# Attention stage: SiLU on ScalarE, routing weights by tanh, both score exponentials close together, no biased steps

## The diff under test

- ScalarE applies `Silu` to the gate product in one instruction, and VectorE's product with 1 + tanh goes away. The gate bank comes free after the SiLU.
- The halving that belonged to the tanh form (`2.0` in the shares) goes away as well. The two routing weights are 0.5 -/+ 0.5 tanh of half the difference of the logits, where before they came from its Exp and a reciprocal.
- No biased steps remain, but for two in the short first iteration.
- The first score exponential moves from step 18 to step 30, the second stays in step 2 of the next iteration. The transposes and the copy that use the first move with it.

```diff
-    BIASED, BIASED_FIRST = (8, 15, 17, 24), (16, 18, 20, 24)
+    BIASED, BIASED_FIRST = (), (16, 20)
...
-    GATED, UP, TANH, MUL, LIFTED, DOWN, SUM = (0, 1), (2, 3), 3, 7, 8, (6, 7), (14, 15)
+    GATED, UP, SILU, LIFTED, DOWN, SUM = (0, 1), (2, 3), 3, 8, (6, 7), (14, 15)
...
-    TURN_S, EARLY_W = KS + 5, 27
-    LAST_TURN, LAST_W, LAST_ATTEND, LAST_ATTENDED = 2, 5, 3, 9
+    EARLY_EXP, TURN_S, EARLY_W = CS - 2, CS - 1, 6
+    LAST_EARLY_W, LAST_TURN, LAST_W, LAST_ATTEND, LAST_ATTENDED = 0, 2, 5, 3, 9
...
-                    nc.vector.tensor_scalar(share[:, 0:2], e2[:, :], 2.0, 2.0, ALU.mult, ALU.add).then_inc(wstep.sem, 1)
-                    dve.wait_ge(wstep.sem, wstep.at(j, 1))
-                    nc.vector.reciprocal(share[:, 0:2], share[:, 0:2]).then_inc(wstep.sem, 1)
-                    dve.wait_ge(wstep.sem, wstep.at(j, 2))
-                    nc.vector.tensor_tensor(share[:, 2:4], share[:, 0:2], e2[:, :], ALU.mult).then_inc(wstep.sem, 1)
-                    dve.wait_ge(wstep.sem, wstep.at(j, 3))
+                    nc.vector.tensor_scalar(share[:, 0:2], e2[:, :], -0.5, 0.5, ALU.mult, ALU.add).then_inc(wstep.sem, 1)
+                    nc.vector.tensor_scalar(share[:, 2:4], e2[:, :], 0.5, 0.5, ALU.mult, ALU.add).then_inc(wstep.sem, 1)
+                    dve.wait_ge(wstep.sem, wstep.at(j, 2))
...
-                for v in begun(j, step, MUL):
-                    dve.wait_ge(th_sb.sem, th_sb.at(j, v + 1))
-                    nc.vector.scalar_tensor_tensor(TH, TH, 1.0, GATE[:, :, :], ALU.add, ALU.mult).then_inc(a1_sb.sem, 1)
                 for v in begun(j, step, LIFTED):
-                    dve.wait_ge(a1_sb.sem, a1_sb.at(j, v + 1))
+                    dve.wait_ge(silu_sb.sem, silu_sb.at(j, v + 1))
...
-                    nc.vector.tensor_tensor(AC(j, v), TH, LIFT[:, :, :], ALU.mult).then_inc(ac_sb.sem, 1)
+                    nc.vector.tensor_tensor(AC(j, v), GS, LIFT[:, :, :], ALU.mult).then_inc(ac_sb.sem, 1)
...
+                    if before is not None and step == (EARLY_W if attention else LAST_EARLY_W):
+                        weights(n - 1, 0)
...
-                        if step == EARLY_W:
-                            weights(n, 0)
...
-                    nc.scalar.activation(e2[:, :], e2[:, :], ACT.Exp).then_inc(e2_sb.sem, 1)
+                    nc.scalar.activation(e2[:, :], e2[:, :], ACT.Tanh, scale=0.5).then_inc(e2_sb.sem, 1)
...
-                    nc.scalar.activation(TH, GATE[:, :, :], ACT.Tanh, scale=0.5).then_inc(th_sb.sem, 1)
+                    nc.scalar.activation(GS, GATE[:, :, :], ACT.Silu).then_inc(silu_sb.sem, 1)
...
-                    if attention and step == KS + 2:
+                    if attention and step == EARLY_EXP:
                         score_exp(n, 0)
...
-                            pe.wait_ge(a1_sb.sem, a1_sb.at(j, v))
+                            pe.wait_ge(silu_sb.sem, silu_sb.at(j, v))
```

More of the change, by code:

```diff
@@ L2517, in attention_and_experts_to_mixture @@
     XMT = XT
-    TH = m.ST[0][:, 0:2, :]
+    GS = m.ST[0][:, 0:2, :]
     AC = lambda j, v: m.t512c[0][:, 0:2, :] if j == LAST and v % 2 else m.ST[1][:, 0:2, :]
@@ L2522, in attention_and_experts_to_mixture @@
     x_ps, x_sb, lg_ps, lg_sb = sig("xt_ps", 1), sig("xt_sb", 1), sig("lg_ps", 1), sig("lg_sb", 1)
-    wstep, e2_in, e2_sb, w_sb = sig("wstep", 4), sig("e2_in", 1), sig("e2_sb", 1), sig("w_sb", 1)
-    gate_ps, up_ps, th_sb, a1_sb, ac_sb = (sig(n, EP) for n in ("gate_ps", "up_ps", "th_sb", "a1_sb", "ac_sb"))
+    wstep, e2_in, e2_sb, w_sb = sig("wstep", 3), sig("e2_in", 1), sig("e2_sb", 1), sig("w_sb", 1)
+    gate_ps, up_ps, silu_sb, ac_sb = (sig(n, EP) for n in ("gate_ps", "up_ps", "silu_sb", "ac_sb"))
     dn, h_sb = sig("dn", EP), sig("h_sb", E)
@@ L2557, in attention_and_experts_to_mixture @@
     batch_gpsimd, batch_vector, batch_scalar, batch_tensor, norm_b, keys_free, products_free, quarters_added = batch_attention(
-        ctx, nc, m, banks_summed=(h_sb.sem, h_sb.at(LAST, E)), banks_gated=(a1_sb.sem, a1_sb.at(LAST, EP)), first_products=products)
+        ctx, nc, m, banks_summed=(h_sb.sem, h_sb.at(LAST, E)), banks_gated=(silu_sb.sem, silu_sb.at(LAST, EP)), first_products=products)
     mixture_sync, mixture_gpsimd, mixture_vector, mixture_scalar, mixture_tensor = capacity_mixture(
@@ L2666, in route @@
                     dve.wait_ge(e2_sb.sem, e2_sb.at(j, 1))
-                    nc.vector.tensor_scalar(share[:, 0:2], e2[:, :], 2.0, 2.0, ALU.mult, ALU.add).then_inc(wstep.sem, 1)
-                    dve.wait_ge(wstep.sem, wstep.at(j, 1))
-                    nc.vector.reciprocal(share[:, 0:2], share[:, 0:2]).then_inc(wstep.sem, 1)
+                    nc.vector.tensor_scalar(share[:, 0:2], e2[:, :], -0.5, 0.5, ALU.mult, ALU.add).then_inc(wstep.sem, 1)
+                    nc.vector.tensor_scalar(share[:, 2:4], e2[:, :], 0.5, 0.5, ALU.mult, ALU.add).then_inc(wstep.sem, 1)
                     dve.wait_ge(wstep.sem, wstep.at(j, 2))
-                    nc.vector.tensor_tensor(share[:, 2:4], share[:, 0:2], e2[:, :], ALU.mult).then_inc(wstep.sem, 1)
-                    dve.wait_ge(wstep.sem, wstep.at(j, 3))
                     dve.wait_ge(top.step.sem, top.step.at(j, top.STEPS))
                     nc.vector.tensor_tensor(top.oh[:, :, :], top.oh[:, :, :], top.over(share[:, :]), ALU.mult).then_inc(wstep.sem, 1)
-                    dve.wait_ge(wstep.sem, wstep.at(j, 4))
+                    dve.wait_ge(wstep.sem, wstep.at(j, 3))
                     nc.vector.tensor_tensor(WT[:, :, :], top.oh[:, 0:2, :], top.oh[:, 2:4, :], ALU.add).then_inc(w_sb.sem, 1)
@@ L2776, in units @@
             def units(j, step):
-                for v in begun(j, step, TANH):
+                for v in begun(j, step, SILU):
                     act.wait_ge(gate_ps.sem, gate_ps.at(j, v + 1))
```

## What the kernel has to compute

```python
k = x @ Wx;  q = x @ Wt                                    # 64 wide
h = tanh(q[:, :, None, :] + k[:, None, :, :] + bt)         # every query with every key
e = exp(einsum('bijq,qo->bij', h, Wa) + ba[0])
v = einsum('bij,bjd->bid', e / (sum(e, -1) + EPS), x)      # added to the residual

logits = flat @ router_w.T
topk_vals, topk_idx = top_k(logits, 2)
topk_w = softmax(topk_vals)                                # the routing weights
g = einsum('sd,edh->esh', flat, w_gate)                    # 8 experts, hidden 256
u = einsum('sd,edh->esh', flat, w_up)
y = einsum('esh,ehd->esd', silu(g) * u, w_down)
out = einsum('esd,se->sd', y, dense_w)                     # added to the residual
```

## Where the time went without the edit

| | |
|---|---|
| time, median of 3 runs | 2143.82 us (2139.68 to 2146.84) |
| profiled execution, own time | 2143.63 us |
| its span in the profile | 2141.7 us |
| busy: TensorE / VectorE / ScalarE / GpSimd | 1803.8 / 1722.7 / 1301.5 / 290.7 us |
| chain that ended last, ScalarE's share | 45% |

### Profiler output for the unedited kernel

The page is one execution under the profiler, slowest core; times in us unless marked ns, Lnnn a source line. Parts: engine busy times, 40 slices in busy tenths (PEclk is TensorE's granted clock), DMA queues, the critical chain, the costliest instruction groups (busy, mean ns, idle before and its releaser), DMA issues.

```text
span 2141.7 us, 31510 instructions
## 1 busy us (share of the span) xinstructions
PE 1803.8 (84%) x11836; PEld 940.8 (44%) x11836; DVE 1722.7 (80%) x4753; ACT 1301.5 (61%) x1371; POOL 290.7 (14%) x344
## 2 busy tenths in 40 slices
PE   6989999799678699999999999999999989765920
PEld 3556656576422143444443444434444564433610
DVE  3677547786787989999999999999999899893632
ACT  1222222332277999999999999999999722011410
POOL 6000012110232100000000000000000000066046
PEclk9898999897798999999999999999999999876965
DMA  5500000000002000000000000000000010022732
GB/s 159 209 1 24 18 18 1 15 1 1 1 1 87 27 1 1 1 1 1 1 1 1 1 1 1 1 1 1 1 1 1 1 79 1 0 74 81 229 92 76
DMA packets 45801, 64.97 MB, mean 30 GB/s; under 512 B 7744, under 2 KB 35921, under 8 KB 44881
## 3 DMA queue, kind: packets, MB, share of 16 engines
q1 hardware_dynamic: 39472, 48.25, 6.8%
q0 software_dynamic: 6176, 14.71, 2.4%
HBM read 37.77 MB, written 23.07 MB: 28 GB/s over the span
## 4 chain that ended last, share of the span: by engine, by line
ACT 45%; PE 8%; POOL 6%; issue 5%; DVE 4%; DMA 0%; POOLq 0%; DVEq 0%
ACT KM L2791 22%; ACT aa_args_and_rf_wgu L2791 11%; ACT KM L2788 5%; POOL queues L2106 3%; POOL KM L2131 3%; ACT ST L2781 2%; ACT aa_args_and_rf_wgu L2788 2%; PE bank L2422 2%; PE bank_pair L1975 1%; ACT t512a L2753 1%; PE bank L2413 1%; PE bank_pair L2434 1%; DVE big L1865 1%; PE bank L2897 1%; PE bank_pair L1984 0%
## 5 line engine op out<-in xcount | busy, mean ns | idle before, releaser
L2791 ACT ACTIVATE KM<-KM 128x2048 f32<-128x2048 f32 x287 | 559.1, 2058 | 0.0
L2607 DVE TENSOR_SCALAR KM<-big 128x512 f32<-128x512 f32 x1148 | 469.6, 486 | 6.2 <-PE bank L2945 5.5
L2945 PE MATMUL bank<-KM,w_a_wa 128*32 128x512 f32 x2640 | 350.8, 606 | 52.1 <-ACT KM L2791 35.4
L205 POOL TENSOR_TENSOR nrstd<-nrstd,minus_half 128x4 f32<-128x4 f32 (+1 forms) x80 | 79.1, 1010 | 1582.7 <-DVE nrstd L182 1582.5
L2791 ACT ACTIVATE aa_args_and_rf_wgu<-aa_args_and_rf_wgu 128x2048 f32<-128x2048 f32 x145 | 290.1, 2057 | 0.0
L2607 DVE TENSOR_SCALAR aa_args_and_rf_wgu<-big 128x512 f32<-128x512 f32 x580 | 238.5, 486 | 5.1 <-PEq L54 3.8
L2945 PE MATMUL bank<-aa_args_and_rf_wgu,w_a_wa 128*32 128x512 f32 x1328 | 178.7, 614 | 26.6 <-ACT aa_args_and_rf_wgu L2791 14.4
L2897 PEld LDWEIGHTS bank<-rf_wd,ST 128*128 128x128 f32 x992 | 120.4, 191 | 98.2 <-issue 85.6
L2916 PE MATMUL bank_pair<-XT,aa_args_and_rf_wgu 128*128 128x256 f32 x512 | 142.9, 403 | 1.0 <-DVE ST L2682 1.0
L2897 PE MATMUL bank<-rf_wd,ST 128*128 128x128 f32 x992 | 142.8, 287 | 0.4 <-DVE h L2697 0.3
L2906 PE MATMUL bank_pair<-XT,aa_args_and_rf_wgu 128*128 128x256 f32 x512 | 141.9, 400 | 0.0
(11 more groups left out here) (449 smaller groups left out, 2952.1 us busy)
## 6 DMA issues: line engine op xcount, KB each, us to landing
queues<-zeros SPq DMA_DIRECT2D x1, 8192.0 KB, 23.9
KM<-queues SPq DMA_DIRECT2D x32, 256.0 KB, 3.8
results<-KM SPq DMA_DIRECT2D x32, 256.0 KB, 3.8
aa_args_and_rf_wgu<-in_w SPq DMA_DIRECT2D x1, 4096.0 KB, 13.7
mf_tv<-in_task_W SPq DMA_DIRECT2D x1, 2048.0 KB, 9.0
la_v<-in_task_W SPq DMA_DIRECT2D x1, 2048.0 KB, 8.8
big<-XN SPq DMA_DIRECT2D x8, 256.0 KB, 2.9
aa_args_and_rf_wgu<-in_wgu SPq DMA_DIRECT2D x1, 2048.0 KB, 8.1
```

Source lines behind the costliest of these rows:

```text
L205: self.nc.gpsimd.tensor_tensor(self.m.nrstd[s][:, 0:self.tiles], self.m.nrstd[s][:, 0:self.tiles], self.m.minus_half[:, 0:self.tiles], ALU ...
L2607: last = nc.vector.tensor_scalar(ARG(n, step)[:, cc, :], KU[:, i * T:(i + 1) * T], q, None, ALU.add)
L2791: last = nc.scalar.activation(ARG(n, step), ARG(n, step), ACT.Tanh)
L2945: last = nc.tensor.matmul(m.bank[g][32 * cc:32 * cc + 32, :], w["a_wa"][:, 30 - 2 * k:62 - 2 * k], ARG(n, step)[:, cc, :], start=k == 0, s ...
```

## Expected

The prediction took ScalarE's work, 65.40 us per iteration, as the time. From 2143.8 us, plus 8 for ScalarE's net gain over sixteen iterations, minus 3 behind the attention, it forecast about 2149 us, range 2138 to 2172.

## Timing with the edit

Change in run time: +1.4%.

The changed kernel took 2175.64 us (median of 4 runs, 2168.23 to 2178.15), the kernel before 2144.94 us beside it: a ratio of 1.0136, interval 1.0117 to 1.0154, so 31 us slower. The forecast was 2149 us with an upper end of 2172.

A forecast was written before the change was run, and what follows sets the result against it.

The forecast's parts named there:

- of it, two table loads: On ScalarE per iteration: one load before the pair of score exponentials, one before the next SiLU, 3.10 us together.
- of it, all else: On ScalarE, four biased steps per iteration become plain ones, 0.65 us less each, 2.60 us per iteration.
- one table load: On ScalarE, a load row of 1.28 us plus a given-up overlap of 0.27 us between instructions.
- VectorE's work, per period: VectorE gains 6.5 us of additions, loses 4.9 us of products and some 0.4 us of small work: about 64.3 us.
- the rest behind it: Behind the attention, the last experts' units lose up to four products on VectorE, given 3 us less.
- What ScalarE does per iteration is therefore the time, as long as the other two stay below it.: Per iteration of 65.40 us, ScalarE is busy for 65.40, VectorE 63.03, TensorE 61.77, so ScalarE sets the pace.
- ScalarE gains 0.50 us per iteration.: Two loads add 3.10 us, plain steps save 2.60 us: net +0.50 us per iteration, about +8 us in sixteen.
- VectorE stops waiting for the Tanh, so its lead should hold.: VectorE's waits for ScalarE's Tanh, 30.3 us of idle in all, end, so it should stay ahead of ScalarE.
- The tables.: On ScalarE, SiLU and Exp need different tables, Tanh is assumed in both: two loads per iteration, 3.10 us.
- Behind the attention ...: After the attention, the last experts' units lose up to four VectorE products, given 3 us less.
- The rival of a VectorE that falls behind: VectorE at 98% busy falls behind, about 1 us per iteration, 2165 us; no chance of its own given.

## Looking back

### Why the prediction was wrong

**The main cause.** The changed kernel is 31 us slower (2175.6 us, ratio 1.0136) because the engines now wait for each other. The forecast put these waits at nothing. In the 14 steady periods (from one routing activation to the next in the attention stage, 914.7 us before) ScalarE's work grew by only 7.1 us, but it now stands idle for 20.7 us where it had no idle time. The last interval behind them, in which no attention steps are left (44.7 us before), is 8.9 us longer. With three instructions moved and all work left in, the kernel takes 2153.3 us (ratio 1.0036), so about 1.0 of the 1.36% goes away by order alone. These three are the routing's Tanh two steps later, the first score exponential with its table load one step earlier, and one copy of the last iteration two steps later.

The two table loads per iteration are why ScalarE's work didn't fall: they take back what the biased steps give. With the loads alone taken away (Tanh in place of SiLU) the kernel takes 2134.4 us, ratio 0.996. That is 1.76% less than with them; this and the 1.0% of the order are each measured from the changed kernel and are not two parts of one sum. The new place of the first exponential is not enough by itself: in the kernel before, with only that moved, the steady periods grew by 2.1 us. The waits inside them came together with the loads and with the additions that VectorE took over.

Step by step, for the 14 steady periods unless said otherwise:

| step of the prediction | predicted | measured |
|---|---|---|
| ScalarE's work, per period | +0.50 us | +0.51 us (busy 914.7 to 921.8 in 14) |
| of it, two table loads | +3.10 us | +2.86 us (busy 881.8 without loads, 921.8 with, in 14) |
| of it, all else | -2.60 us | -2.35 us (busy 914.7 to 881.8 in 14) |
| one table load | 1.55 us | 1.41 us |
| VectorE's work, per period | 64.3 us | 64.6 us (904.5 in 14) |
| ScalarE's waits, per period | 0 | 1.48 us (20.7 in 14) |
| last interval, without attention steps | no change | +8.9 us |
| the rest behind it | -3 us | -3.0 us |

- *"What ScalarE does per iteration is therefore the time, as long as the other two stay below it."* This step failed. The other two did stay below it, at 64.6 and 62.6 us of about 65.8, and ScalarE still stood idle, for 1.48 us per period. That an average below the limit wasn't enough is shown by the moves: the same work in another order has a steady time of 924.0 us instead of 942.5. The reading behind it is argued from the timelines: TensorE has crowded steps around the end of an iteration, VectorE the routing in the middle, ScalarE the loads at the end, and six buffers carry at most six steps of lead from one to the other.
- *ScalarE gains 0.50 us per iteration.* The sum came out at 0.51, by luck: both of its terms were some 0.25 us too large, and the errors cancel. One load was put at 1.55 us and costs 1.41, since the overlap that it gives up is 0.10 us (a Tanh of 1.90 us at a pitch of 1.80) and not 0.27. The 0.27 was read from a recorded duration, and in the trace of before the same Tanh shows 1.94 us at 853 us and 2.17 us at 1691 us, both at a pitch of 1.80 us; the pitch is the cost.
- *VectorE stops waiting for the Tanh, so its lead should hold.* This failed too. The old wait went, but VectorE now fills its buffers while ScalarE loads a table and TensorE stands still, and its additions wait 15.7 us for TensorE; later it is behind, and ScalarE waits 11.5 us for the difference of the logits, which its routing Tanh reads. The loads aren't needed for that second wait: without them it is 13.8 us, with VectorE busy nearly all the time. Moving the routing's Tanh two steps later took this wait away and made the steady periods 8.8 us shorter, while ScalarE's wait for the gate product of the expert units grew by 5.6 us.
- *The tables.* That Tanh shares a table with SiLU and with Exp was assumed, and the trace bears it out: two loads per iteration and no more, none between SiLU and Tanh and none between the exponential and Tanh. The Trainium skill, page "ScalarE: Activation LUTs", section on what a table load costs, gives 1283 ns and a drain of 1380 ns, some 2.66 us per switch. The load row here is 1283 ns as well, but the whole switch costs 1.41 us between full-size activations, so no drain of that size is seen, and the measurement decides. By the page's figure, as an estimate, the first exponential would start 4.46 us after the start of the Tanh in front of the load (1.80 and 2.66); it starts 3.21 us after it.
- *"Behind the attention ..."* The prediction gave 3 us for products that VectorE loses here, and the stretch behind the last interval is 3.0 us shorter. That this is for the reason given isn't shown: with three places moved the same products are gone and the stretch takes 422.7 us, as before (422.8). The last interval in front of it was not looked at. There VectorE's copy of the transposed scores stood first in its list and waited for a transpose that comes last on TensorE. In the kernel before with only the exponential, its transposes and its copy moved, this interval grew from 44.7 to 53.6 us while the steady periods grew by 2.1 us, and the whole kernel took 2157.3 us (ratio 1.0064).
- *The rival of a VectorE that falls behind*, at 1 us per iteration and 2165 us, came nearest, but its 1 us had no working, and it took VectorE's work as the reason. The waits are 1.48 us per period, and the last interval comes on top.

That VectorE had too much work is not the cause in the changed kernel. One biased step per iteration put back took 20.7 us of work from VectorE and left the time where it was (2176.4 us). It is the floor below: without the loads VectorE is busy for 99.3% of the steady periods, and a period is only 0.6 us shorter than before.

Open is what TensorE's lower clock behind its pause of 2.74 us is worth by itself. In the steady periods it came only with the pause and the loads, and moving the exponential a step earlier didn't remove it. It isn't the whole loss: with three places moved the steady granted clock is 0.98 as well, and 18.5 us of the 27.7 lost in the steady periods are back. Nor was SiLU with its loads run with all four biased steps in place, so it isn't measured how much of the steady waits comes from the loads and how much from the additions that VectorE took over.

### What to carry to other kernels

Where three engines are each over 90% busy, a sum of one engine's work gives a lower bound of the time and not the time: write down at which step each engine's list waits for which step of another's, and what a new pause on one engine does to the lead of the next. An operation that stands first in an in-order list is only harmless if its input comes early, also in the short last iteration, where the same step numbers mean other distances in time. Here 40.0 us of table loads cost 36.5 us of steady time, though the engine that loads also had idle time in the same iterations; count the loads against what the new function saves before anything else.

### What the runs showed of the hardware

- A switch of the activation table costs 1.41 us between two large activations: 1283 ns of load, and the overlap of about 0.1 us that two activations otherwise have (a Tanh of 1.90 us at a pitch of 1.80). SiLU on 128x1024 values took 1.0 us, as Tanh did in the same place with the loads taken out (1.0 us). This agrees with the Trainium skill, "ScalarE activation tables: per-element evaluation and per-set limits", the section on what a function is on this engine: the function makes no difference to the instruction's time, a change of set costs one load.
- TensorE's granted clock fell from 1.00 to 0.70 and then 0.50 behind a pause of 2.74 us, and read 0.95 again from 4 to 6 us behind the pause. Behind a pause of 1.31 us, in the kernel without loads, the steady stretch shows 1.00. Behind one of 2.05 us, in the kernel with three places moved, it fell in one iteration (a scoring step of 1.94 us instead of 1.06) and not in the one before. Four 128x128 transposes took 1.12 us at the lower clock and 0.66 us at the higher.
